# 48 columns of W beside A: values turned on TensorE and added by VectorE

**Trace summary.** How to read it: one execution, slowest core, us unless ns; L and a number is a source line. 1 busy time by engine, 2 the same in 40 slices (tenths; PEclk the granted TensorE clock), 3 DMA queues, 4 the chain that set the end, 5 groups by cost and what they waited for, 6 DMA issues and landing times.

```text
span 218.4 us, 2971 instructions
## 1 busy us (share of the span) xinstructions
PE 213.5 (98%) x1096; PEld 171.2 (78%) x1096; DVE 169.1 (77%) x262; ACT 54.8 (25%) x87; POOL 71.7 (33%) x81
## 2 busy tenths in 40 slices
PE   7999999999999999999999999999999999999993
PEld 7787887787877888788887887878887888788782
DVE  1789998999998399999999989499996995170411
ACT  3688426524011230033100431037103300000000
POOL 6010380041443212415643274113552500672200
PEclk9999999999999999999999999999999999999999
DMA  5999999886679964789998989866899962266551
GB/s 195 373 410 401 252 371 392 242 276 266 194 233 297 384 248 168 237 268 347 323 311 290 373 257 314 305 231 239 293 333 375 351 254 96 48 232 104 116 128 50
DMA packets 14672, 57.76 MB, mean 265 GB/s; under 512 B 3812, under 2 KB 4196, under 8 KB 10668
## 3 DMA queue, kind: packets, MB, share of 16 engines
q0 software_dynamic: 7344, 35.30, 48.6%
q1 hardware_dynamic: 7024, 21.73, 28.3%
q10 hardware_dynamic: 288, 0.52, 0.7%
HBM read 58.95 MB, written 11.01 MB: 320 GB/s over the span
## 4 chain that ended last, share of the span: by engine, by line
PE 98%; DVE 0%; issue 0%; POOL 0%; POOLq 0%
PE main_ps L1016 24%; PE main_ps L1017 23%; PE main_ps L1018 23%; PE main_ps L1076 4%; PE main_ps L1048 4%; PE ps_b L972 3%; PE ps_b L973 3%; PE main_ps L1052 3%; PE main_ps L1056 3%; PE main_ps L953 2%; PE main_ps L1069 2%; PE ps_a L1003 1%; PE ps_a L1004 0%; PE ps_b L993 0%; PE ps_b L983 0%; DVE out_sb L756 0%
## 5 line engine op out<-in xcount | busy, mean ns | idle before, releaser
L729 DVE SCALAR_TENSOR_TENSOR acc<-rows,a_entry,acc 128x1024 f32<-128x1024 f32 x75 | 96.3, 1284 | 11.7 <-DMA rows<-table,fetch 9.7
L1016 PE MATMUL main_ps<-w_hi,x_hi 128*128 128x512 f32 x224 | 88.6, 396 | 0.0
L1017 PE MATMUL main_ps<-w_lo,x_hi 128*128 128x512 f32 x224 | 87.3, 390 | 0.0
L1018 PE MATMUL main_ps<-w_hi,x_lo 128*128 128x512 f32 x224 | 87.3, 390 | 0.0
L392 POOL DMA_INDIRECT rows<-table,fetch x40 | 53.3, 1332 | 101.0 <-DVE acc L729 89.9
L1018 PEld LDWEIGHTS main_ps<-w_hi,x_lo 128*128 128x128 f32 x224 | 42.0, 188 | 9.0
L1016 PEld LDWEIGHTS main_ps<-w_hi,x_hi 128*128 128x128 f32 x224 | 42.1, 188 | 8.3
L1017 PEld LDWEIGHTS main_ps<-w_lo,x_hi 128*128 128x128 f32 x224 | 42.1, 188 | 8.2
L476 ACT ACTIVATE x_hi<-x_lo_raw 128x1024 fp32r<-128x1024 f32 (+2 forms) x18 | 16.8, 946 | 17.5 <-DMA x_lo_raw<-x_t 17.5
L626 DVE TENSOR_TENSOR x_lo<-x_lo_raw,x_hi 128x1024 fp32r<-128x1024 f32 (+2 forms) x19 | 19.9, 1053 | 0.3
L515 ACT ACTIVATE out_sb<-main_ps 128x1024 f32<-128x1024 f32 x12 | 12.2, 1015 | 25.6 <-PE main_ps L1018 24.4
(11 more groups left out here) (105 smaller groups left out, 145.3 us busy)
## 6 DMA issues: line engine op xcount, KB each, us to landing
out<-out_sb SPq DMA_DIRECT2D x15, 512.0 KB, 5.6
x_lo_raw<-x_t SPq DMA_DIRECT2D x14, 512.0 KB, 9.0
w_lo_raw<-w_t SPq DMA_DIRECT2D x7, 512.0 KB, 7.8
x_lo_raw<-x_t SPq DMA_DIRECT2D x3, 256.0 KB, 6.1
rows<-table,fetch POOLq DMA_INDIRECT x40, 8.6
w_lo_raw<-w_t ACTq DMA_DIRECT2D x2, 256.0 KB, 4.3
set_sums<-acc SPq DMA_DIRECT2D x1, 512.0 KB, 2.6
out<-out_sb SPq DMA_DIRECT2D x2, 256.0 KB, 2.3
```

The source lines that it names most:

```text
L729: return dve.scalar_tensor_tensor(to, rows_r, a_r, to, ALU.mult, ALU.add)
L1016: pe.matmul(to, x_hi[:, u % RING, k, x], w_hi[:, k, o], start=start, stop=False)
L1017: pe.matmul(to, x_hi[:, u % RING, k, x], w_lo[:, k, o], start=False, stop=False)
L1018: return pe.matmul(to, x_lo[:, u % RING, k, x], w_hi[:, k, o], start=False, stop=stop)
```

**Starting point.**

| what | us |
|---|---|
| median of three runs | 219.73 |
| the profiled execution, its own time | 220.04 |
| its span in the trace | 218.4 |
| TensorE busy | 213.5 |
| weight loads (beside the products) | 171.2 |
| VectorE busy | 169.1 |
| POOL busy | 71.7 |
| ScalarE busy | 54.8 |

**Task.**

```python
base = x @ W_base.T + b_base             # x 2048 x 1024, W 1024 x 1024
a = x @ A.T                              # A 16 x 1024
user_part = einsum('bor,br->bo', B_user[user_indices], a)   # tables 1250 x 1024 x 16
item_part = einsum('bor,br->bo', B_item[item_indices], a)
y = base + 2 * (user_part + item_part + a @ W_common.T)
```

**Modification.** With A's 16 columns the weight of `rank_a` left most of the array's 128 columns unused. Now 48 columns of W (outputs 976 to 1023) stand beside A: the weight `a_w` has 16 + 48 high columns and 16 + 48 low ones. ScalarE copies the 48 in (`put_side`) once W is split; the first unit runs with zeros there, as tiles 0 and 1 are done in full width. The result (128 partitions x 256 samples) goes to bank A instead of B, ScalarE copies it to SBUF (`copy_at`), TensorE turns it with two transposes a unit (`turn_at`) into bank B, and one reduction of VectorE adds high and low half (`take_turned`). It replaces `turn_a_values`. For tiles 2 to 15 the second half's products of `base_step` are 464 columns wide instead of 512. The 48 columns are added by VectorE: for tiles 2 to 11 into the output buffer after ScalarE's evacuation of the other 976 (`add_side`), for tiles 12 to 15 to the sums that were fetched back. A tile's banks are free, and its store may start, only after `add_side`. The order on all engines is rewritten around this; some scratch tiles become parts of the rows buffer.

```diff
+SIDE = (P - 2 * R) // 2
+MAIN_F = OUT_F - SIDE
+BESIDE = R + SIDE
-TURNS_A = tuple(f"lt{u}" for u in range(UNITS))
-TURNS_B = ("rank", "rows0", "at0", "at1", "at2", "rows1", "ent0", "at3", "ent1", "rows2", "at4", "at5", "ent2",
-           "rows3", "at6", "ent3", "rows4", "at7", "ent4")
+TURNS_A = ("at0", "at1", "lt0", "at2", "lt1", "at3", "lt2", "lt3", "at4", "lt4", "at5", "lt5", "at6", "lt6", "at7",
+           "lt7")
+TURNS_B = ("rank", "rows0", "tu0", "tu1", "tu2", "rows1", "ent0", "tu3", "ent1", "rows2", "tu4", "tu5", "ent2",
+           "rows3", "tu6", "ent3", "rows4", "tu7", "ent4")
...
+            pool.memset(a_w[:, :, :, R:BESIDE].bitcast(f32), 0.0).then_inc(side_cleared, 1)
...
+            def copy_at(u):
+                act.wait_ge(bank_a_filled, turn_a(f"at{u}") + 1)
+                if u:
+                    act.wait_ge(bank_b_filled, turn_b(f"tu{u - 1}") + 1)
+                act.activation(at_sb[:, :], at_ps, ACT.Copy).then_inc(bank_a_taken, 1)
+
+            def put_side():
+                act.wait_ge(bank_a_filled, turn_a("at0") + 1)
+                act.wait_ge(w_lo_done, KC + 1)
+                act.activation(a_w[:, :, 0, R:BESIDE], w_hi[:, :, MAIN_F:OUT_F].bitcast(f32), ACT.Copy).then_inc(side_ready, 1)
+                act.activation(a_w[:, :, 1, R:BESIDE], w_lo[:, :, MAIN_F:OUT_F].bitcast(f32), ACT.Copy).then_inc(side_ready, 1)
...
+            def take_turned(u):
+                dve.wait_ge(bank_b_filled, turn_b(f"tu{u}") + 1)
+                dve.tensor_reduce(a_side[:, UT * u:UT * (u + 1), :],
+                                  turned_ps.rearrange("p (t h r) -> p t r h", t=UT, h=2),
+                                  axis=AX.X, op=ALU.add).then_inc(bank_b_taken, 1)
+                dve.wait_ge(bank_b_taken, turn_b(f"tu{u}") + 1)
+
+            def add_side(t):
+                dve.wait_ge(evacuated, t + 1)
+                dve.tensor_tensor(out_sb[:, t % 2, MAIN_F:OUT_F], main_ps[t % MAINS][:, MAIN_F:OUT_F],
+                                  a_side[:, t, R:BESIDE], ALU.add).then_inc(side_added, 1)
...
+                beside = brought_sums[of[0]][:, MAIN_F:OUT_F]
+                link(dve.tensor_tensor(beside, beside, a_side[:, t, R:BESIDE], ALU.add))
...
             def rank_a(u):
                 wait_x_lo(u)
-                my_bank_b(f"at{u}")
+                if u:
+                    pe.wait_ge(side_ready, 2)
+                my_bank_a(f"at{u}")
+                both = a_w.rearrange("p k h r -> p k (h r)")
                 for k in range(KC):
-                    pe.matmul(at_ps, a_hl[:, k, :], x_hi[:, u % RING, k, :], start=(k == 0), stop=False)
-                    done = pe.matmul(at_ps[0:R, :], a_hl[:, k, 0:R], x_lo[:, u % RING, k, :], start=False,
+                    if k:
+                        pe.matmul(at_ps[0:BESIDE, :], a_w[:, k, 0, :], x_lo[:, u % RING, k, :], start=False, stop=False)
+                    done = pe.matmul(at_ps, both[:, k, :], x_hi[:, u % RING, k, :], start=(k == 0),
                                      stop=(k == KC - 1))
+                    if k == 0:
+                        pe.matmul(at_ps[0:BESIDE, :], a_w[:, k, 0, :], x_lo[:, u % RING, k, :], start=False, stop=False)
+                done.then_inc(bank_a_filled, 1)
+
+            def turn_at(u):
+                pe.wait_ge(bank_a_taken, turn_a(f"at{u}") + 1)
+                my_bank_b(f"tu{u}")
+                for j in range(UT):
+                    t = slice(j * P, (j + 1) * P)
+                    done = pe.transpose(turned_ps[:, t], at_sb[:, t], ident[:, :])
                 done.then_inc(bank_b_filled, 1)
...
+            def wait_main(t):
+                if t >= MAINS:
+                    pe.wait_ge(evacuated, t - MAINS + 1)
+                    if UT <= t - MAINS < FIRST_BACK:
+                        pe.wait_ge(side_added, sides_before(t - MAINS + 1))
...
-                x, o = slice(j * P, (j + 1) * P), half_of(part)
-                to = main(t, part)
+                x, o = slice(j * P, (j + 1) * P), slice(part * BANK, BANK if part == 0 else MAIN_F)
+                to = main_ps[t % MAINS][:, o]
...
             rank_a(0)
             first_tiles(6)
+            turn_at(0)
+            first_tiles(7)
             rank_a(1)
-            first_tiles(7)
+            base(2, range(0, 1), start=True)
+            turn_at(1)
             turn_low(0)
-            base(2, range(0, 1), start=True)
+            base(2, range(1, 2))
             rank_a(2)
             left_of(0, (False, False))
             last_of(0, stop=True).then_inc(tile_done, 1)
             last_of(1, stop=True).then_inc(tile_done, 1)
+            turn_at(2)
+            base(2, range(2, 3))
+            pack_rows(1)
             turn_low(1)
-            base(2, range(1, 2))
-            pack_rows(1)
-            base(2, range(2, 3))
+            base(2, range(3, 4))
             pack_entries(0)
```

More of the change, by code:

```diff
@@ L201, in rec_kernel @@
         ones_f = rows[:, 0, 0:P]
-        spare = rows[:, 3, 0:SETS * SETC].rearrange("p (s j) -> p s j", j=SETC)
+        spare, position, out_set = [rows[:, 3, i * P:i * P + SETS * SETC].rearrange("p (s j) -> p s j", j=SETC)
+                                    for i in range(3)]
+        idx_i, wrap, in_mask, row_or_absent = [rows[:, 3, i * P:i * P + COLS] for i in range(3, 7)]
+        idx_i = idx_i.bitcast(i32)
         ones = rows[:, 2, 0:P // 2].bitcast(bf16)
@@ L546, in _ @@
             make_w_hi(7)
+            copy_at(0)
             act.wait_ge(last_loaded, 16 * BLOCKS)
@@ L550, in _ @@
             act.activation(left_w[:, :], left_raw, ACT.Copy).then_inc(shared_hi, 1)
+            put_side()
             first_part(0)
@@ L553, in _ @@
             spread_a(0)
+            copy_at(1)
+            make_x_hi(3, 0)
+            copy_low(0)
             first_part(1)
-            copy_low(0)
+            make_x_hi(3, 1)
             second_part(1)
             spread_a(1)
-            make_x_hi(3, 0)
-            make_x_hi(3, 1)
+            copy_at(2)
             act.wait_ge(shared_lo, 2)
@@ L566, in _ @@
             spread_a(2)
+            copy_at(3)
             copy_low(2)
@@ L575, in _ @@
             evacuate(3)
+            copy_at(4)
             make_x_hi(5, 0)
@@ L582, in _ @@
             copy_low(4)
+            copy_at(5)
             first_part(5)
@@ L590, in _ @@
             evacuate(6)
+            copy_at(6)
             first_part(6)
@@ L598, in _ @@
             evacuate(8)
+            copy_at(7)
             first_part(7)
@@ L844, in _ @@
             row_products(0, range(4, 5))
+            add_side(2)
             make_x_lo(4, 1)
@@ L863, in _ @@
             take_rows(3)
+            add_side(6)
             row_products(2, range(2, 4))
+            take_a(6)
             make_onehot(4)
-            row_products(2, range(4, 5))
-            take_a(6)
-            row_products(2, range(5, 7))
+            row_products(2, range(4, 7))
             take_entries(3)
             row_products(2, range(7, CHUNKS))
+            add_side(7)
             make_x_lo(7, 0)
@@ L1023, in base @@
                     wait_x_lo(t // UT)
-                    if t >= MAINS:
-                        pe.wait_ge(evacuated, t - MAINS + 1)
+                    wait_main(t)
                 for k in ks:
@@ L1069, in left_of @@
                         pe.matmul(main(UT * u + j, half), low_t[q, u % LOW_RING, UT * P:NLT], left_w[q, :],
-                                  start=starts[j], stop=stop)
+                                  start=starts[j], stop=stop, skip_group_check=(UT * u + j == UT))
             def last_of(t, stop=False):
@@ L1076, in last_of @@
                     done = pe.matmul(main(t, part), low_t[:, u % LOW_RING, j * P:(j + 1) * P],
-                                     last_w[:, half_of(part)], start=False, stop=stop)
+                                     last_w[:, half_of(part)], start=False, stop=stop, skip_group_check=(t == UT))
                 return done
@@ L1134, in _ @@
                     rank_a(5)
-                    base(t1, range(4, KC)).then_inc(tile_done, 1)
+                    base(t1, range(4, 6))
+                    turn_at(5)
+                    base(t1, range(6, KC)).then_inc(tile_done, 1)
                 elif u == 3:
@@ L1144, in _ @@
                     rank_a(6)
-                    base(t1, range(4, KC)).then_inc(tile_done, 1)
+                    base(t1, range(4, 6))
+                    turn_at(6)
+                    base(t1, range(6, KC)).then_inc(tile_done, 1)
                 elif u == 4:
@@ L1155, in _ @@
                     rank_a(7)
-                    base(t1, range(4, KC)).then_inc(tile_done, 1)
+                    base(t1, range(4, 6))
+                    turn_at(7)
+                    base(t1, range(6, KC)).then_inc(tile_done, 1)
                 elif u == 5:
```

116 lines of the change are left out of this document (59 added, 57 removed).

**After the run.** Faster: a run takes 1.2% less time than it did.

The changed kernel takes 216.95 us, the median of four runs (216.55 to 217.35), against 219.65 for the kernel before on the same chips; the ratio is 0.9875, with a 95% interval of 0.9852 to 0.9897. It is faster by 2.7 us. Forecast were 5.3 us less and 214.5 us: the direction and the main mechanism held and the time lies inside the range, but the gain is half of the likeliest one. The time also lies outside 213.4 to 215.4, which the forecast gave 0.65; 216 to 218 was set aside for a late gather chain, and that did not come.

What follows compares the result with a forecast made beforehand. The prediction took TensorE's instruction issue as the bound (98% of the chain): 220.04 - 7.1 (narrower products) + 1.8 (transposes) + 0 (rank_a) = 214.7, 214.4 on the median, forecast 214.5 us; range 213.2 to 217.8.

Steps and rivals of the forecast that it cites:

- late gather chain: Rival: VectorE's row products end 3 us or more later, last indirect add lands behind last store; 216 to 218, chance 0.12.
- Main products: Second half of base_step, tiles 2 to 15: 336 products at 464 columns save 21.3 ns each, 7.1 us.
- Right: Signs on TensorE if the forecast holds: 205 ns narrow, 227 wide, rank_a's 16 products 1.83 us, last product near 209.4.
- rank_a: Product for A on TensorE: wider weight loads hide behind 256-column products, so 0 added; upper bound 6.1 us.
- the first rival: In rank_a, wide weight loads are not hidden: pairs take 322 instead of 227 ns, 6.1 us more, 220.6; chance 0.08.
- turn_at: Added transposes on TensorE, two for each of eight units: 0.23 us a unit, 1.8 us in all, bounds 0.9 and 2.8.
- The waits: New waits across engines: put_side ready near 29.0, needed at 30.8; row products start near 43.7, end within 2 us of 182.99.
- an early stall: Rival: early steps wait for put_side, or copy_at stands behind a late load; 215.5 to 216.5, chance 0.12.
- The sum: Whole kernel: 220.04 - 7.1 + 1.8 + 0 = 214.7, or 214.4 on the runs' median; forecast 214.5 us.

Runs made afterwards that it cites:

- experiment 2: Changed kernel with base_step back to 512 columns in both halves, all additions kept, 48 columns counted twice: 222.03 us, ratio 1.0108.
- experiment 3: Changed kernel with each half's steps run together and, from tile 8, a different streamed width (512 to 256 columns) per half: 215.47 us in one execution.
- experiment 6: Changed kernel with each half's steps run together; from tile 8 weight and streamed columns varied per half: 512-column products 230.5 ns (64 weight columns), 232.0 (32).

**Why the prediction was right, and where its size was off.**

**The step that failed** is "Main products": "Each saves 48 x 0.443 = 21.3 ns: 336 x 21.3 = 7.1 us". It measured 5.1 us (experiment 2 against the changed kernel). The rule was drawn through two points, 512 columns at 226.7 and 256 at 113.8, which stand as two to one. They do by chance: the second point was taken with weights of 16 and 32 columns and from another operation. With the 128 weight columns of the main products 256 columns need 120.0 ns (experiment 3), and 256, 320, 416 and 512 lie on 0.42 ns a column plus 13.3. By that line 48 columns are worth 20 ns and 6.7 us. This is what the rule N/2.4 plus a constant of the Trainium skill gave ("TensorE: Matmul & The Clock Gate", section Back-to-back issue gap); the page gives it for an isolated product, and the trace agrees with its slope, not with its 2.5 ns. The rest of the loss has two parts. 464 columns stand 3 ns above the line even in a run (210 for 206.7), so a run saves 16.7. Alternating with 512, a narrow product saves 12.7 net, as the wide ones rise. 336 x 12.7 would be 4.3 us; it measured 5.1, since interruptions cost more at full width: behind rank_a a step takes 1.369 us in experiment 2 where 1.360 is the settled value (1.387 in the kernel before), and alternating it takes 1.32 as elsewhere. Over tiles 2 to 15 the main steps exceed their settled values by 3.0 us in experiment 2 and by 2.2 in the changed kernel, which is the missing 0.8.

That the time lies inside the range all the same is luck in part. Its upper end, 217.8, was set for a gather chain that ends late, and the loss came from elsewhere. "Right" was to look like 205 and 227 ns, and the last product near 209.4; it was 207 and 233 ns, and 210.58.

**rank_a.** "I take 0": it measured 1.87 us for a unit against 1.83 before, 0.3 us in eight. The reading behind it, that a 128-column load behind a 256-column product costs nothing, does not hold: with 128 weight columns such products come at 120.0 ns (experiment 3) and with 64 at 114.0 (experiment 6). Taken in turn, as rank_a now does, that is 117.0 on average, and 16 products in 1.87 us are 116.9. The weight loads and products of the changed kernel at the end of rank_a(6), beside the earlier trace rows:

```profile
109.97 0.13 PEld L1030 LDWEIGHTS ps_a<-x_lo,a_w 128*64 128x64 f32 x1
110.09 0.19 PEld L1031 LDWEIGHTS ps_a<-x_hi,a_w 128*128 128x128 f32 x1
110.21 0.19 PEld L1090 LDWEIGHTS main_ps<-w_hi,x_hi 128*128 128x128 f32 x1
```

The load of 0.19 us at 110.09 is followed by the next at 110.21; loads overlap each other, as the prediction took it, and the first rival's 6.1 us did not come. The Trainium skill's rule on row groups ("TensorE: Matmul & The Clock Gate", Part 3, What overlaps and what doesn't) has these rows against it as well.

**turn_at.** Forecast 1.8 us. A group that stands alone costs 0.22, and 8 x 0.22 = 1.8; doubling them added 1.6 to 1.7. Right.

**The waits.** put_side was forecast in place near 29.0 and asked for near 30.8. ScalarE and TensorE of the changed kernel:

```profile
27.29 0.51 ACT L535 ACTIVATE a_w<-w_hi 128x384 fp32r<-128x384 f32 x1
27.70 0.51 ACT L536 ACTIVATE a_w<-w_lo 128x384 fp32r<-128x384 f32 x1
...
30.11 0.28 PE L1031 MATMUL ps_a<-x_hi,a_w 128*128 128x256 f32 x1
```

In place at 28.2, used at 30.11; with the earlier start of 0.73 us both are as forecast. VectorE's row products start at 42.91 (43.7 was forecast, 43.0 after that shift) and their end, beside the earlier trace rows, is 1.0 us earlier than before, 0.7 of it by the earlier start, within the 2 forecast:

```profile
42.91 0.75 DVE L767 TENSOR_SCALAR acc<-rows,a_entry 128x1024 f32<-128x1024 f32 x1
...
181.96 0.16 DVE L935 TENSOR_REDUCE longest<-total 128x1 f32<-128x5 f32 x1
```

So neither the gather chain nor an early stall took anything, and the list of waits has none of TensorE for add_side: it has 1.2 us of waiting for TensorE in all, at its first products.

**The sum, with what was measured:** 219.65 - 5.1 (narrow products) + 2.4 (all else) = 216.95. Of the 2.4 the traces show 2.0 on TensorE: 1.3 from the transposes' starts to what follows them, 0.3 by which the main steps of experiment 2 sum to more than before (together turn_at's price, near 1.7), and rank_a's 0.3. Another 0.3 is the longer time around the span, 2.0 us where the prediction kept that of the kernel before at 1.6. So of the 2.6 us between forecast and measured gain 2.0 are the narrow products and 0.3 each rank_a and the time around the span.

**What to carry to other kernels.**

Two lengths of one operation give its price only if both stand in the same stream with the same weights; between different shapes a proportional fit can be chance, and a fixed part then hides in it. Narrowing the streamed operand by a tenth was worth 15 ns a product here, where its cycles are 20, and a part of the loss came from two widths in turn; products of one width in runs gave back 0.5 us. And what stands behind the bottleneck is worth a look before more is taken off: here the gather chain would end the kernel near 213 us.

**What the runs showed of the hardware that was not expected.**

- The distance of equal products settles. After an interruption or a change of width 512 columns come at 224 to 236 ns for some six to eleven products and then hold 226.7; alternating with 464 they never settle and repeat a pattern of three steps (1.316, 1.326 and 1.325 us).
- 464 columns alternate between 205 and 215 ns in runs behind 512, but stay at 207 to 210 behind a run of 472; 416 alternates between 184 and 189; 320 and, once settled, 384 are even within 1 ns.
- A shorter weight load (32 or 64 columns instead of 128) made 512-column products no faster: 232.0 and 230.5 ns against 226.7. At 256 columns it did: 117.8 and 114.0 ns against 120.0.
